# Between the two attentions of a decoder layer: the order of query, context and value products, and the engine and place of weight remainders

### What is the reference?

```python
# x, ctx: (16, 64, 512)
# block 1: self-attention, 32 heads of 16, 8 key/value heads, rotary embedding, causal
xq, xk, xv = rope(x @ Wq1), rope(x @ Wk1), x @ Wv1
x = norm(x + softmax(causal(xq @ xk.T / 4)) @ xv @ Wo1)
# block 2: attention to the context, 32 heads of 128, 8 key/value heads, rotary embedding, key mask
q, k, v = rope(x @ Wq2), rope(ctx @ Wk2), ctx @ Wv2
x = norm(x + softmax(masked(q @ k.T / sqrt(128))) @ v @ Wo2)
# block 3: dense layer, kept only where a row and an output's cluster score a hit
dots = softmax(x @ centroids.T / 0.1); hits = dots > 0.01
out = where(any(hits, 1)[:, None] & any(hits, 0)[assignments][None, :], x @ weight.T + bias, 0)
x = norm(x + out)
```

### What was edited?

On PE the first two of the four first query products now stand ahead of the last tile's first transposes, and the first two context transposes ahead of the other query products. The first key/value product stands ahead of the last value products (`pv_stage`), the second behind them, and the last output product (`wo_stage`) behind that. Tile 6's output product writes bank 7 and no longer bank 0. The orders on ACT and DVE follow. The remainders of the first query weights change engines: heads 0 and 1 from POOL to DVE, where they stand at the head of the last tile's list, and heads 2 and 3 from DVE to POOL. On POOL the remainders of the first key/value weights (`wkv_low`) stand ahead of the last `norm` and the first rotary sums, and in the first slot the next group's query weight remainders stand ahead of one rotary sum. The split contexts `cT` are laid out by tile (tile, chunk, token) where before they were (chunk, token), and lie ahead of `qT2` in the arena.

```diff
--- before.py
+++ after.py
@@ -121,8 +121,8 @@
         w2q_s = [cut(v, c=EC, j=2, f=2, n=P) for v in parts(r2, EC * HG * D2)]
         w2kv_s = [cut(v, c=EC, n=2 * D2) for v in parts(r2, EC * 2 * D2)]
         w2o_s = [cut(v, h=HG, n=E) for v in parts(r2, HG * E)]
+        cT = [cut(v, t=T, c=EC, n=P) for v in parts(r2, EC * B * S)]
         qT2 = [cut(v, j=2, b=4, h=2, q=S) for v in parts(r2, HG * 2 * P)]
-        cT = [cut(v, c=EC, n=B * S) for v in parts(r2, EC * B * S)]
         kT2 = cut(r2.take(4 * P), i=2, n=2 * P)
         v2 = [[cut(v, i=2, n=D2) for v in parts(r2, 2 * D2)] for _ in range(2)]
         pT2 = [cut(v, i=2, n=2 * P) for v in parts(r2, 4 * P)]
@@ -276,7 +276,7 @@
 
         def out_bank(v):
 
-            return banks[0] if isinstance(v, int) and v >= T - 2 else banks[7]
+            return banks[0] if isinstance(v, int) and v == T - 1 else banks[7]
 
         def ctx_bank(t):
 
@@ -552,9 +552,7 @@
                     if first:
                         pe.wait_ge(r_table, 2)
                     pe.wait_ge(s_vl, v + 1)
-                    if is_last(v):
-                        pe.wait_ge(s_al, v)
-                    elif not first:
+                    if not first:
                         pe.wait_ge(s_res, v)
                 pe.wait_ge(s_pl, 4 * v + 2 * half_ + 2)
                 for j in range(2 * half_, 2 * half_ + 2):
@@ -591,10 +589,6 @@
                 pe.wait_ge(s_al, v + 1)
                 if first:
                     pe.wait_ge(s_w1ol, HG)
-                if is_last(v):
-                    pe.wait_ge(s_res, v)
-                elif is_last(t):
-                    pe.wait_ge(s_qke, 6 * t + 4)
                 product(out_bank(v)[:], lambda a, c: at1[a][:, c, :, :].rearrange("p b q -> p (b q)"),
                         lambda b, c: w1out[b][:, 2 * (c % 2) + c // 2, :], 4).then_inc(s_wo, 1)
 
@@ -705,8 +699,7 @@
                     mm.then_inc(c_q, 1)
 
             def kv_proj(c, i):
-                tok = slice((2 * c + i) * P, (2 * c + i + 1) * P)
-                return product(BKV2[:, 256 * i:256 * i + 256], lambda a, e: cT[a][:, e, tok],
+                return product(BKV2[:, 256 * i:256 * i + 256], lambda a, e: cT[a][:, 2 * c + i, e, :],
                                lambda b, e: w2kv_s[b][:, e, :], EC)
 
             def kv_pair(u, c):
@@ -844,31 +837,32 @@
 
 
             v = T - 1
+            pe.wait_ge(s_x1l, 2)
+            pe.wait_ge(c_wql, 4)
+            q_proj(0, 0, 0)
+            q_proj(0, 0, 1).then_inc(c_q, 1)
             pt_stage(v, 0)
             pt_stage(v, 1)
-            pe.wait_ge(s_xl, T)
-            pe.wait_ge(s_rq, T)
-            pe.wait_ge(s_res, v)
-            pe.wait_ge(s_x1l, 2)
-            pe.wait_ge(c_wql, 4)
-            for j in range(2):
-                q_proj(0, j, 0)
-                q_proj(0, j, 1).then_inc(c_q, 1)
-            pt_stage(v, 2)
-            pt_stage(v, 3)
-            pv_stage(v, 0, False)
-            pv_stage(v, 1, False)
             pe.wait_ge(s_cp, 4 * T)
             ctx_turn(0)
             ctx_turn(1)
-            pe.wait_ge(c_rq, 1)
-            wo_stage(v, v, False)
+            pe.wait_ge(s_xl, T)
+            pe.wait_ge(s_rq, T)
+            q_proj(0, 1, 0)
+            q_proj(0, 1, 1).then_inc(c_q, 1)
+            pt_stage(v, 2)
+            pt_stage(v, 3)
             pe.wait_ge(c_wkl, 2)
             pe.wait_ge(s_rk, T)
             pe.wait_ge(s_vr, T)
+            pe.wait_ge(c_xl, 1)
+            kv_proj(0, 0)
+            pv_stage(v, 0, False)
+            pv_stage(v, 1, False)
             pe.wait_ge(c_xl, 2)
-            kv_proj(0, 0)
             kv_proj(0, 1).then_inc(c_kv, 1)
+            pe.wait_ge(c_rq, 1)
+            wo_stage(v, v, False)
             x1_stage(v - 1, None, banks[7])
             pe.wait_ge(s_res, T)
             pe.wait_ge(s_x1l, 4)
@@ -1194,7 +1188,7 @@
 
             def ctx_high(t):
                 act.wait_ge(c_xT, t + 1)
-                copy(cT[0][:, :, t * P:(t + 1) * P], ctx_bank(t)[:].rearrange("p (c n) -> p c n", c=EC), c_xh)
+                copy(cT[0][:, t, :, :], ctx_bank(t)[:].rearrange("p (c n) -> p c n", c=EC), c_xh)
 
             def q_high(u, c, j):
 
@@ -1293,11 +1287,13 @@
 
 
             v = T - 1
-            for u in range(4):
-                p_high(v, u, False)
-            at_high(v, False)
+            p_high(v, 0, False)
+            p_high(v, 1, False)
             ctx_high(0)
             ctx_high(1)
+            p_high(v, 2, False)
+            p_high(v, 3, False)
+            at_high(v, False)
             act.wait_ge(s_x1n, v)
             copy(res[:, v - 1, :], x1n, s_x1c)
             x1_high(v - 1, banks[7])
@@ -1487,8 +1483,11 @@
                 following, ahead, old, oldest = tile_stages(i)
                 v, w = i - 1, i - 2
                 sub(i, 0, not old)
+                if not following:
+                    wq_low(0, 2)
                 sub(i, 1, not old)
                 if not following:
+                    wq_low(0, 3)
                     norm(i, 0)
                     value_low(i)
                     sub(i, 2, False)
@@ -1505,9 +1504,6 @@
                 norm(i, 3)
                 key_low(i + 1)
                 value_low(i)
-                if not ahead:
-                    wq_low(0, 0)
-                    wq_low(0, 1)
                 if old:
                     root1(v)
 
@@ -1569,11 +1565,11 @@
                     sum_q(2)
                 if is_unit(u + 1):
                     sum_k(u + 1)
-                if is_unit(u + 3):
-                    sum_q(u + 3)
                 if starts_with(u):
                     wq_low(1, 0)
                     wq_low(1, 1)
+                if is_unit(u + 3):
+                    sum_q(u + 3)
                 if split and c == 1:
                     wq_low(g + 1, 2)
                     wq_low(g + 1, 3)
@@ -1597,12 +1593,12 @@
 
             v = T - 1
             norm(v, 2)
+            wkv_low(0, 0)
+            wkv_low(0, 1)
             norm(v, 3)
             sum_first(0, 0)
             sum_first(0, 1)
             root1(v - 1)
-            wkv_low(0, 0)
-            wkv_low(0, 1)
             sum_k(0)
             root1(v)
             sum_first(1, 0)
@@ -1803,16 +1799,16 @@
                 following, ahead, old, oldest = tile_stages(i)
                 v, w = i - 1, i - 2
                 if not following:
+                    wq_low(0, 0)
+                    wq_low(0, 1)
                     masked_max(i, 0, False)
                     norm1(w)
                     masked_max(i, 1, False)
-                    wq_low(0, 2)
                     at_low(v)
                     total(i, 0)
                     masked_max(i, 2, False)
                     total(i, 1)
                     x1_low(w)
-                    wq_low(0, 3)
                     add1(v)
                     masked_max(i, 3, False)
                     return
@@ -1859,8 +1855,8 @@
 
             def ctx_low(t):
                 dve.wait_ge(c_xh, t + 1)
-                low(cT[1][:, :, t * P:(t + 1) * P], ctx_bank(t)[:].rearrange("p (c n) -> p c n", c=EC),
-                    cT[0][:, :, t * P:(t + 1) * P], c_xl)
+                low(cT[1][:, t, :, :], ctx_bank(t)[:].rearrange("p (c n) -> p c n", c=EC),
+                    cT[0][:, t, :, :], c_xl)
 
             def rope_first(u, j):
 
@@ -2041,25 +2037,25 @@
             v = T - 1
             dve.wait_ge(d_cs, 16 * T)
             total(v, 2)
-            p_low(v, 0)
-            total(v, 3)
-            p_low(v, 1)
             dve.wait_ge(s_kl, T)
             dve.wait_ge(s_vl, T)
             dve.wait_ge(d_table, 64)
             rope_first(0, 0)
+            p_low(v, 0)
+            total(v, 3)
+            p_low(v, 1)
+            ctx_low(0)
+            ctx_low(1)
             p_low(v, 2)
             p_low(v, 3)
             rope_first(0, 1)
             stats1(v - 1)
             moments1(v - 1)
+            norm1(v - 1)
             at_low(v)
-            ctx_low(0)
-            ctx_low(1)
-            norm1(v - 1)
+            rope2_k(0, 0, True)
             add1(v)
             stats1(v)
-            rope2_k(0, 0, True)
             dve.tensor_tensor(pair_sum[:], ident[:, 0:NC], ident[:, NC:P], ALU.add).then_inc(f_ps, 1)
             moments1(v)
             x1_low(v - 1, banks[7])
```

### Where does the old version spend its time?

One profiled execution on the slowest core, in us unless ns is written; L12 is line 12 of the kernel. 1 busy time (PEld: TensorE's weight loads), 2 busy tenths in 40 slices (PEclk: granted clock), 3 DMA queues, 4 the chain that ended last, 5 costly groups with the idle time before them and its releaser, 6 DMA issues.

```text
span 794.4 us, 13805 instructions
## 1 busy us (share of the span) xinstructions
PE 764.3 (96%) x4809; PEld 652.7 (82%) x4809; DVE 596.3 (75%) x1143; ACT 323.4 (41%) x684; POOL 404.6 (51%) x381
## 2 busy tenths in 40 slices
PE   6799999989999999999999999999999999999996
PEld 4688888888878888888888888888888888887874
DVE  4689999887877777686677768667776866686777
ACT  4566666633432423342333334233333423333335
POOL 7667767754654444464444445454444535354303
PEclk9799999999999999999999999999999999998998
DMA  7710004022343222222332222233222222240002
GB/s 183 195 33 18 17 17 122 5 63 68 87 120 95 79 54 81 54 53 53 98 76 64 79 53 53 53 91 72 75 79 53 54 53 81 48 110 3 2 0 107
DMA packets 107876, 53.56 MB, mean 67 GB/s; under 512 B 80448, under 2 KB 96960, under 8 KB 107840
## 3 DMA queue, kind: packets, MB, share of 16 engines
q1 hardware_dynamic: 107008, 51.51, 25.5%
q10 hardware_dynamic: 576, 1.05, 0.4%
q0 software_dynamic: 256, 0.52, 0.3%
HBM read 32.62 MB, written 2.10 MB: 44 GB/s over the span
## 4 chain that ended last, share of the span: by engine, by line
PE 66%; DVE 16%; POOL 6%; issue 6%; ACT 2%; DMA 2%; SPq 1%; DVEq 0%; POOLq 0%; ACTq 0%
PE bank L767 18%; PE bank L702 15%; PE bank L506 10%; DVE arena_r L1693 5%; PE s_bank L781 4%; PE bank L530 2%; PE s_bank L783 2%; PE bank L751 2%; DVE small L1789 2%; PE bank L587 2%; PE bank L927 2%; PE s_bank L751 1%; DVE arena_f L1777 1%; POOL arena_f L1553 1%; DMA arena_f<-in_L_attn_Wo 1%
## 5 line engine op out<-in xcount | busy, mean ns | idle before, releaser
L767 PE MATMUL bank<-arena_r 128*128 128x512 f32 x768 | 193.9, 402 | 0.0
L1036 ACT ACTIVATE arena_r<-bank 128x256 fp32r<-128x256 f32 (+2 forms) x249 | 105.3, 460 | 205.7 <-PE bank L734 84.4
L702 PE MATMUL bank<-arena_r 128*128 128x512 f32 x720 | 185.3, 400 | 1.6 <-POOL arena_r L1534 1.1
L767 PEld LDWEIGHTS bank<-arena_r 128*128 128x128 f32 x768 | 141.3, 191 | 27.5
L702 PEld LDWEIGHTS bank<-arena_r 128*128 128x128 f32 x720 | 130.6, 188 | 31.0 <-POOL arena_r L1534 1.5
L506 PE MATMUL bank<-arena_r 128*128 128x256 f32 (+1 forms) x1056 | 147.0, 294 | 2.3 <-DVE arena_r L1693 1.5
L506 PEld LDWEIGHTS bank<-arena_r 128*128 128x128 f32 x1056 | 137.2, 191 | 10.2 <-DVE arena_r L1693 3.4
L1693 DVE TENSOR_TENSOR arena_r<-bank,arena_r 128x256 fp32r<-128x256 f32 (+2 forms) x217 | 99.5, 484 | 42.9 <-ACT arena_r L1036 42.1
L1036 ACT ACTIVATE arena_r<-arena_f 128x512 fp32r<-128x512 f32 (+1 forms) x178 | 104.0, 638 | 60.6 <-DMA arena_f<-arena_f 44.5
L1693 DVE TENSOR_TENSOR arena_r<-arena_f,arena_r 128x512 fp32r<-128x512 f32 (+1 forms) x95 | 89.4, 949 | 15.4 <-ACT arena_r L1036 15.0
L1525 POOL TENSOR_TENSOR arena_f<-arena_f 128x512 f32<-128x512 f32 x30 | 39.2, 1308 | 113.9 <-DVE arena_f L1882 113.8
(11 more groups left out here) (164 smaller groups left out, 1191.3 us busy)
## 6 DMA issues: line engine op xcount, KB each, us to landing
arena_f<-arena_f SPq DMA_DIRECT2D x120, 128.0 KB, 2.5
arena_f<-in_L_xattn_Wo SPq DMA_DIRECT2D x8, 1024.0 KB, 5.7
arena_f<-in_L_xattn_Wq SPq DMA_DIRECT2D x14, 512.0 KB, 4.0
arena_f<-in_x SPq DMA_DIRECT2D x8, 256.0 KB, 3.0
arena_f<-in_x SPq DMA_DIRECT2D x1, 2048.0 KB, 10.1
arena_f<-in_L_xattn_Wk SPq DMA_DIRECT2D x8, 256.0 KB, 3.0
arena_f<-in_L_xattn_Wv SPq DMA_DIRECT2D x8, 256.0 KB, 3.3
arena_f<-in_ctx SPq DMA_DIRECT2D x8, 256.0 KB, 3.1
```

Source lines behind the costliest of these rows:

```text
L702: mm = pe.matmul(BQ2[f][:], w2q_s[a][:, e, j, f, :], xT[b][:, e, tok], start=(e == 0 and n == 0), stop=(e == EC - 1 and n == 2))
L767: mm = pe.matmul(BO2[i][:], at2[a][:, h, i * P:(i + 1) * P], w2o_s[b][:, h, :], start=(h == 0 and n == 0), stop=(h == HG - 1 and n == 2))
L1036: act.activation(dst, src, ACT.Copy).then_inc(done, 1)
```

### How fast was the old version?

| what | value |
| --- | --- |
| time, median of 3 runs | 792.45 us (791.98 to 793.5) |
| the profiled execution's own time | 796.18 us |
| its span in the profile | 794.4 us |
| granted TensorE clock, mean | 0.984 |
| PE busy (matmuls) | 764.3 us, 96% |
| DVE busy | 596.3 us, 75% |
| POOL busy | 404.6 us, 51% |
| ACT busy | 323.4 us, 41% |
| chain that ended last, PE's share | 66% |
| chain that ended last, DVE's and POOL's share | 16% and 6% |

### What did the forecast say?

PE was taken to bound the stretch between the attentions, with only its gaps changeable: -2.95 us from three gaps, +1.8 us of new delays, net -1.15 us, so 791.3 us, range 789.3 to 793.4.

### Faster or slower?

New time over old: 0.9956, so close to no change.

The changed kernel took 789.54 us (median of 20 runs, 785.65 to 795.8) against 792.35 us (20 runs, 789.5 to 798.02) of the kernel before. The ratio is 0.9956, 95% interval 0.9936 to 0.9975: 3.5 us faster, with 2.0 to 5.1 us inside the interval (the two medians lie 2.8 us apart). The forecast of 791.3 us had the direction, but a size of only 1.15 us, and the case it held most likely, a change within 0.2%, did not come.

What follows compares the result with a forecast made beforehand.

Steps and rivals of the forecast that it cites:

- the case it held most likely: Whole kernel: a time within 0.2% of the kernel before, chance 0.52; faster by over 0.2% had 0.38, slower 0.10.
- The prediction's frame: Last tile of the first attention into the second's first slots: PE almost gapless, products unchanged; three gaps, 3.45 us, in reach.
- addition of the last output, now uncovered: End of the first attention: the last output product's addition (0.68 us) is covered only by a group of transposes, about +0.4 us.
- The loss on DVE: Last tile: two remainders of 0.68 us ahead of DVE's masking, one given up later; next output product about 0.4 us later.
- The wait for the second scaling: PE's 1.79 us gap ending on POOL's second-quarter scaling: early query products leave 0.5 us of it, -1.29 us.
- The key/value remainders: POOL, last tile: 2.74 us go ahead of the last scaling, where POOL idled 1.78; last transposes wait about 1.0 us.
- The wait ahead of the last output product: PE's 0.59 us gap there is covered by the second key/value product and goes, -0.59 us.
- The wait in the first slot: PE's 1.07 us gap, waiting for remainders POOL began behind a rotary sum; they now come first, so it goes.
- new place and layout of the contexts: Split contexts: layout leaves counts and sizes of the instructions as they are; given nothing.
- The strongest way to the other side: Last tile: POOL's four remainders (about 5.7 us) delay both scalings by full load, PE loses about 3 us more, 794.3 us.

### Why the prediction had the direction and missed the size

The main cause of the faster time is that PE's waits between the attentions were filled with products that were ready. Read from start to start in the traces, the change takes 3.12 us from two stretches of PE's list (37.96 to 36.11 us up to the first slot, 25.17 to 23.90 us behind it), while PE's busy time in them stayed (34.67 and 34.64 us, 24.10 and 23.90 us); the measured ratio of 0.9956 is 3.5 us, with an interval of 2.0 to 5.1. The two largest parts were each shown by undoing one of them: with the first query products put back behind the last tile's first transposes the first stretch took 38.22 us, 2.11 more, and with the next group's query weight remainders put back behind a rotary sum on POOL the second took 25.19 us, 1.29 more. The new order of the key/value, value and output products was not undone by itself; its terms below are read from the two traces.

The prediction's frame held: PE bounds this stretch, its work stays, and only its gaps can be filled or made. Its net of 1.15 us came from terms of which several were mis-sized. In the table "measured" is the difference of the two traces from start to start, with the time that the same instructions take without a gap taken off.

| term | predicted, us | measured, us |
| --- | --- | --- |
| first query products over the wait for POOL's second scaling | -1.29 | -1.95 |
| query remainders on DVE at the head of the last tile, for the next output product | +0.4 | -0.27 |
| key/value remainders ahead of POOL's last scaling | +1.0 | +0.58 |
| last output product behind the second key/value product | -0.59 | -0.58 |
| addition of the last output, now uncovered | +0.4 | +0.59 |
| first key/value product ahead of the value products | none | -0.47 |
| not assigned (follow-on times that differ by 0.01 to 0.1 each) | | +0.25 |
| up to the first slot | -0.08 | -1.85 |
| query remainders ahead of the rotary sum in the first slot | -1.07 | -1.27 |
| both | -1.15 | -3.12 |

- **The loss on DVE, forecast at 0.4 us, was a gain of 0.27.** This step failed in sign. The prediction read only that DVE had two remainders more ahead of its masking and never asked whether DVE was busy there. It was not: in the kernel before it had idled 1.59 us ahead of the first masked copy, and in the changed kernel that copy still waits 0.40 us for PE, so both remainders were free, and the one that had stood ahead of the previous tile's remainder was out of its way. With only this exchange of query weight remainders between DVE and POOL put into the kernel before, the output product came 4.54 us after the value products, against 4.82 before.
- **The wait for the second scaling: 0.5 us was to be left, and none was.** The prediction charged POOL's two new remainders, 2.6 us, with too much of their length. The scaling ended only 0.4 us later, 10.3 us after the value products began against 9.9 before: 1.2 us of POOL's idle time there was filled, and two of its operations were shorter (1.42 and 1.54 us before, 1.04 and 1.05 now; why is not shown). The query products covered all of it. The exchange of remainders made this possible: undone in the changed kernel, it made the first query product wait 1.33 us. Put alone into the old order it only made the gap longer, 2.06 us for 1.79.
- **The key/value remainders cost 0.58 us, not 1.0.** The mechanism was right, the size was off. About half of the difference is that the pair took 2.55 us and not the 2.74 read from the kernel before; the rest is rounding and small slack. With the last scaling put ahead of them, the gap of 0.43 us went and one of 1.71 us came ahead of the key/value product.
- **A term was missing.** In the kernel before the 24 value products take 3.35 us from start to the next transposes, in the changed one 2.88. Their second half had waited for DVE's remainder of the last quarter: no row of idle time shows it in that trace, but with only the contexts moved, in the kernel before, the same wait is listed, as 0.15 us of idle PE ended by DVE, with the two halves starting 1.83 us apart where a half takes about 1.44 (half of 2.88). The key/value product ahead now covers it.
- **The wait ahead of the last output product agrees in its net, by luck.** The prediction let the 0.59 us of idle time go. From start to start the old place cost 0.83 us, which went, and the new place costs 0.25, behind the second key/value product; the net is 0.58.
- **The wait in the first slot was forecast rightly**, but the whole 1.23 us of it went, of the 1.27 by which the second stretch got shorter, and not only the 1.07 us of idle time that the row states.

What held also: the new place and layout of the contexts was given nothing, and alone in the kernel before it left the first stretch at 37.95 us and the second 0.36 longer, by a wait for a transfer. What it allows is the early order of the context copies. Counted from the arena's list of tensors, the low parts of the contexts had begun at the elements of the first attention's keys and run on over its padded values and probabilities, which the last value products still read. Moved and laid out by tile, the parts of the first two tiles lie over the split inputs and the turned queries, which nobody reads any more by then. That the early context copies are impossible in the old place was counted from the code and not tried. The strongest way to the other side, POOL delaying both scalings by its full load, did not come: counted from the value products, the second quarter's scaling ended 0.4 us later and the last one 0.1 us earlier than before (15.8 against 15.9 us).

### What carries over to other kernels?

When PE bounds a seam between two stages, list its waits there and look for products of the next stage whose operands are ready; then look one step back, at what makes those operands late, and move that into time in which an engine waits anyway. Before charging an added instruction to an engine, read whether that engine was idle at that place: a charge by its duration alone had the wrong sign here. Changes that do nothing or harm alone (the exchange of remainders) can be what makes another pay, so test them both alone and taken out of the whole.

### What did the runs show of the hardware?

**A gap costs PE more than its idle row.** Ahead of the second slot's query product PE was idle 1.07 us by the profile, yet from the start of the output product to the start of the query product passed 4.08 us against 2.85 us without a gap, 1.23 more; ahead of the second transpose it was 1.95 for a row of 1.79. The excess, 0.16 us in both, is the time by which consecutive rows of PE overlap where nothing waits (a transpose row of 0.60 us at 165.90 is followed by the next at 166.34); a wait breaks it up. The ends of PE's rows are modelled, so the starts are the firmer reading. The Trainium skill, "TensorE: Matmul & The Clock Gate", section "Single matmul latency", gives for a bf16 matmul alone a constant of about 166 ns at full clock on top of its columns; the 0.16 us here agree with it.

**Behind a gap of about 2 us the clock fell in one run and not in another.** With the exchange of remainders alone in the kernel before, PE waited 0.17 and then 2.06 us for POOL, and the granted clock was 0.68 in the 2 us around the end of the gap and 0.50 (1.2 GHz of 2.4) in the next 2 us; 1.5 us were lost. One execution was traced. In the run with the query products behind the transposes a gap of 2.07 us at the same place was followed by a clock of 1.00. The Trainium skill, "TensorE: Matmul & The Clock Gate", section "What's actually happening", says that the clock has two levels and is at half when the engine has been idle; the 0.50 agrees, and the two runs show that the same gap may or may not bring it. The changed kernel has no wait there over 0.43 us, and so perhaps less of this exposure; how often the kernel before lost clock there was not measured.

**The time of one execution goes largely with the granted clock.** Of the 20 runs of the changed kernel the three with a mean clock of 0.996 or 0.997 took 785.65 to 786.04 us, and those at 0.986 took 790.16 to 794.24, still 4 us apart. In the second batch of the kernel before, 0.996 went with 789.18 and 790.01 us and 0.982 with 797.2 and 797.97. With the first query products put back behind the transposes the 12 runs fell into two groups, 789.79 to 791.79 us at 0.990 to 0.994 and 795.92 to 797.86 us at 0.983 or 0.984. At the same clock of 0.996 or 0.997 the changed kernel is 3.1 to 4.4 us faster, though in another batch. The whole spread is larger than the change, and it is why a change of 3 us is read from stretches of the trace and only confirmed by the times.
